# Moving two of VectorE's four hat passes to ScalarE in a deformable convolution, and reordering the start

**Profiler page.** The page is one execution under the profiler, slowest core; times in us unless marked ns, Lnnn a source line. Parts: engine busy times, 40 slices in busy tenths (PEclk is TensorE's granted clock), DMA queues, the critical chain, the costliest instruction groups (busy, mean ns, idle before and its releaser), DMA issues.

```text
span 750.8 us, 16776 instructions; the slowest of 8 cores (741.9 to 750.8 us)
## 1 busy us (share of the span) xinstructions
PE 620.8 (83%) x7097; PEld 395.4 (53%) x7097; DVE 337.6 (45%) x537; ACT 279.6 (37%) x749; POOL 43.3 (6%) x33
## 2 busy tenths in 40 slices
PE   2888999999999999999799976666667756776795
PEld 1354777777576777776775432332233323323452
DVE  5599987867559887644332211111111111111233
ACT  0235654554156444551444432222222222222331
POOL 6232011001000000000000000000000000000001
PEclk9899999999999999999999999898998799879999
DMA  8874333334408722266969999999999999999995
GB/s 229 247 194 105 86 86 86 86 95 110 93 2 225 226 58 57 58 206 211 314 246 320 342 343 343 336 323 339 349 342 332 333 341 347 343 319 338 350 346 237
DMA packets 36639, 175.34 MB, mean 234 GB/s; under 512 B 4304, under 2 KB 13904, under 8 KB 17360
## 3 DMA queue, kind: packets, MB, share of 16 engines
q1 hardware_dynamic: 34976, 172.38, 71.7%
q10 hardware_dynamic: 1584, 1.83, 0.9%
HBM read 165.54 MB, written 8.65 MB: 232 GB/s over the span
## 4 chain that ended last, share of the span: by engine, by line
PE 49%; DMA 42%; DVE 3%; issue 3%; ACT 2%; SPq 0%; DVEq 0%; POOL 0%; POOLq 0%
DMA weights<-wspec 13%; DMA hat<-wspec 10%; PE turn_ps L751 9%; PE v_ps L705 7%; PE conv_ps L772 7%; PE conv_ps L769 6%; DMA xpad<-wspec 5%; DMA pixels<-wspec 4%; DMA x<-wspec 4%; PE conv_ps L773 4%; PE l_ps L1603 4%; DMA x<-residual 4%; PE v_ps L719 3%; PE l_ps L1694 2%; DMA x<-x 2%
## 5 line engine op out<-in xcount | busy, mean ns | idle before, releaser
L1545 DVE COPY ys<-l_ps 128x256 f32<-128x256 f32 x128 | 54.4, 425 | 279.1 <-PE l_ps L1603 279.1
L1419 ACT ACTIVATE yt<-l_ps 64x32 f32<-64x32 f32 x256 | 48.9, 191 | 225.8 <-PE l_ps L1615 222.5
L372 ACT ACTIVATE samp<-turn_ps 128x512 f32<-128x512 f32 x156 | 86.5, 598 | 59.4 <-PE turn_ps L751 59.4
L569 DVE TENSOR_TENSOR outer<-rowh,hat 128x768 f32<-128x768 f32 (+1 forms) x116 | 91.7, 853 | 29.3 <-PE turn_ps L751 29.3
L751 PEld LDWEIGHTS turn_ps<-table_ident,outer 128*128 128x128 f32 x624 | 71.4, 141 | 34.8 <-issue 21.2
L751 PE MATMUL turn_ps<-table_ident,outer 128*128 128x128 f32 x624 | 84.6, 275 | 2.1 <-ACT samp L372 2.1
L1603 PE MATMUL l_ps<-weights,xs 128*16 128x256 f32 x768 | 57.8, 424 | 31.6 <-DMA weights<-wspec 31.6
L344 ACT ACTIVATE val<-v_ps 128x432 f32<-128x432 f32 (+1 forms) x86 | 42.9, 499 | 79.6 <-PE v_ps L705 77.5
L705 PE MATMUL v_ps<-samp,patch 64*64 64x144 f32 (+2 forms) x1928 | 66.9, 278 | 5.1 <-DVE val L524 3.4
L772 PE MATMUL conv_ps<-val,wcs 128*128 128x384 f32 (+1 forms) x192 | 67.9, 435 | 0.0
L705 PEld LDWEIGHTS v_ps<-samp,patch 64*64 64x64 f32 x1928 | 56.4, 133 | 16.8 <-ACT val L344 8.3
(11 more groups left out here) (158 smaller groups left out, 666.6 us busy)
## 6 DMA issues: line engine op xcount, KB each, us to landing
weights<-wspec SPq DMA_DIRECT2D x48, 1024.0 KB, 33.0
x<-wspec SPq DMA_DIRECT2D x24, 1024.0 KB, 33.9
patch<-xn_scratch SPq DMA_DIRECT2D x72, 256.0 KB, 5.1
xpad<-wspec SPq DMA_DIRECT2D x14, 1024.0 KB, 33.5
pixels<-wspec SPq DMA_DIRECT2D x14, 1024.0 KB, 33.1
hat<-wspec SPq DMA_DIRECT2D x14, 1024.0 KB, 33.5
outer<-wspec SPq DMA_DIRECT2D x14, 1024.0 KB, 32.9
pixels<-xq SPq DMA_DIRECT2D x16, 256.0 KB, 5.6
```

What stands on the lines that cost most here:

```text
L372: act.activation(samp[:, :, 4 * k:4 * k + 4, 2 * (k % 3):2 * (k % 3) + W], turn_ps[bank(i, k)][:].rearrange("p (g r c) -> p g r c", g=DG, ...
L569: return dve.tensor_tensor(dst, rows[:, :, :, None].to_broadcast([128, n, WIN, WIN]), cols[:, :, None, :].to_broadcast([128, n, WIN, WIN]) ...
L1419: act.activation(dst, src, ACT.Identity).then_inc(s_ce, 1)
L1545: dve.tensor_copy(ys[n % 3][:].rearrange("p q o -> p (q o)"), m_ps[n % 3][:, 0:256]).then_inc(s_y, 1)
```

**Timings so far.**

| stretch, us | PE | DVE | ACT | clock | GB/s moved |
|---|---|---|---|---|---|
| 20 to 30 | 8.23 | 8.65 | 2.93 | 0.77 | 256 |
| 40 to 60 | 17.33 | 19.69 | 8.20 | 1.00 | 187 |
| 60 to 80 | 17.22 | 19.46 | 13.21 | 1.00 | 83 |
| 80 to 100 | 19.88 | 17.53 | 11.96 | 1.00 | 80 |
| 120 to 140 | 19.91 | 17.18 | 10.14 | 1.00 | 122 |
| 180 to 200 | 19.69 | 16.82 | 8.10 | 1.00 | 98 |
| 220 to 240 | 19.16 | 19.11 | 13.28 | 1.00 | 166 |
| 240 to 260 | 19.91 | 17.17 | 10.15 | 1.00 | 209 |
| 320 to 340 | 19.91 | 7.06 | 10.13 | 1.00 | 203 |
| whole span, 750.8 | 620.8 | 337.6 | 279.6 | | 234 |

**Computes.**

```python
def _bilinear_gather(xg, py, px):
    y0 = jnp.floor(py); x0 = jnp.floor(px)
    wy = py - y0; wx = px - x0
    ...
    return corner(y0i, x0i, (1 - wy) * (1 - wx)) + corner(y0i, x0i + 1, (1 - wy) * wx) \
         + corner(y0i + 1, x0i, wy * (1 - wx)) + corner(y0i + 1, x0i + 1, wy * wx)

om = _grouped_conv(x, offset_w, offset_b, DG)
off = om[:, :DG * 2 * KK].reshape(B, DG, KK, 2, Ho, Wo)
mask = jax.nn.sigmoid(om[:, DG * 2 * KK:]).reshape(B, DG, KK, Ho, Wo) * 2.0
...
val = _bilinear_gather(xg, py, px) * mask[:, :, None]
out = jnp.einsum('bgckhw,ogck->bohw', val, w)
...
x = x + _L0_conv_ref(_gn(x), ...)
x = x + _L1_conv_ref(_gn(x), ...)     # rfft2, contraction with complex weights, irfft2
```

**Patch.** The absolute value and the cut of the hats go from VectorE to ScalarE (`cut`: Abs, then Relu of 1 - d, in place), except the row half of the very first chunk. The difference (`differences`) and the product with the mask (`masked`) stay on VectorE, the second now after the products of its step. ScalarE makes the cut in the middle of its copies of the turned taps. At the start the second image's moments are taken ahead of the first hats, its first five chunks are normalized from an earlier point, its statistics matmuls move forward, GpSimd takes its root ahead of the fourth chunk instead of the eighth, and two of three clock-filling matmuls among the first turns are left out.

```diff
--- before.py
+++ after.py
@@ -323,7 +323,7 @@
             pool.wait_ge(s_pow, 1)
             root(0)
             for c in range(NCH):
-                if c == NCH - 1:
+                if c == 3:
                     root(1)
                 centre(0, c)
             all_images(pool, step)
@@ -374,8 +374,11 @@
             def first_rows(n, c):
                 if c == 0:
                     act.wait_ge(s_v, 6 * n + 6)
+                    act.wait_ge(s_off, PRIME + 2 * n - 1)
+                if c == 3:
                     act.wait_ge(s_off, PRIME + 2 * n)
                 if c < 5:
                     normalize(n, c)
@@ -386,9 +389,23 @@
                 act.wait_ge(s_conv, PRIME + NCH * b)
                 act.activation(wcs[:], wcv[:], ACT.Identity, scale=rs[:, 0:1]).then_inc(s_ws, 1)
+            def cut(n, c):
+                at = PRIME + NCH * n + c
+                d = near[c % 3][:, 72 if n == c == 0 else 0:]
+                act.wait_ge(s_near, at + 1)
+                act.activation(d, d, ACT.Abs).then_inc(s_abs, 1)
+                act.wait_ge(s_abs, at + 1)
+                act.activation(d, d, ACT.Relu, bias=ones[:, 0:1], scale=-1.0).then_inc(s_min, 1)
             def first_step(b):
+                if b == 0:
+                    cut(0, 2)
                 weights_turned(b, 1, range(2))
                 scale_weights(b)
+                cut(b, 3)
                 weights_turned(b, 1, range(2, 7))
                 maps_bias(b + 1, 0)
                 weights_turned(b, 1, range(7, TAPS))
@@ -397,6 +414,7 @@
             def last_step(b):
                 weights_turned(b + 1, 0, range(3))
+                cut(b + 1, 2)
                 maps_bias(b + 1, 1)
                 weights_turned(b + 1, 0, (3,))
                 maps_sorted(b + 1, 1, 0)
@@ -412,8 +430,13 @@
                 elif prep and t == NCH:
                     last_step(b)
                 else:
-                    if t < NCH:
-                        weights_turned(b, t + 1, taps_turned(t + 1))
+                    taps = taps_turned(t + 1) if t < NCH else []
+                    weights_turned(b, t + 1, taps[:4])
+                    if t <= 4:
+                        cut(b, t + 3)
+                    elif prep and t < NCH:
+                        cut(b + 1, t - 6) if t >= 6 else None
+                    weights_turned(b, t + 1, taps[4:])
                     if t == 0:
                         scale_weights(b)
                 if prep and t == 1:
@@ -441,15 +464,20 @@
             maps_bias(0, 0)
             for i in range(2):
                 maps_sorted(0, 0, i)
+            act.wait_ge(s_const, 16 * NCONST)
+            cut(0, 0)
+            cut(0, 1)
+            for c in range(3):
+                first_rows(1, c)
             maps_bias(0, 1)
+            act.wait_ge(s_edge, 16 * NEDGE)
+            weights_turned(0, 0, range(2))
             for i in range(2):
                 maps_sorted(0, 1, i)
-            act.wait_ge(s_edge, 16 * NEDGE)
-            weights_turned(0, 0, range(TAPS))
-            act.wait_ge(s_const, 16 * NCONST)
+            weights_turned(0, 0, range(2, TAPS))
             def first_of_all(b, t, prep):
-                upper_values(0, 0, lambda c: first_rows(1, c))
+                upper_values(0, 0, lambda g: first_rows(1, g + 3))
                 act.wait_ge(s_smp, sampled(0, 0))
                 first_step(0)
@@ -541,9 +569,8 @@
                 dve.wait_ge(s_fl, 3)
                 dve.tensor_copy(fint[:], fone[:, 1:2]).then_inc(s_fl, 1)
-            def hats(n, c):
-
-                at = PRIME + NCH * n + c
+            def differences(n, c):
                 maps = omt[:, c].rearrange("p k a u -> p (k a u)")
                 dve.wait_ge(s_cp, PRIME + 4 * (2 * n + c // 4 + 1))
                 d = near[c % 3]
@@ -552,13 +579,23 @@
                 elif n > 0:
                     dve.wait_ge(s_out[2], PRIME + TILES * n - (1 if c == 0 else 0))
                 dve.tensor_tensor(d, maps[:, 0:144, None].to_broadcast([128, 144, WIN]), base, ALU.add).then_inc(s_near, 1)
-                dve.wait_ge(s_near, at + 1)
-                dve.scalar_tensor_tensor(d, d, -1.0, d, ALU.mult, ALU.max).then_inc(s_abs, 1)
-                dve.wait_ge(s_abs, at + 1)
-                dve.tensor_scalar(d, d, 1.0, -1.0, ALU.min, ALU.add).then_inc(s_min, 1)
-                dve.wait_ge(s_min, at + 1)
+            def first_rows():
+                d = near[0][:, 0:72]
+                dve.wait_ge(s_near, PRIME + 1)
+                dve.scalar_tensor_tensor(d, d, -1.0, d, ALU.mult, ALU.max).then_inc(s_pass, 1)
+                dve.wait_ge(s_pass, 3)
+                dve.tensor_scalar(d, d, 1.0, -1.0, ALU.min, ALU.add).then_inc(s_pass, 1)
+                dve.wait_ge(s_pass, 4)
+            def masked(n, c):
+                maps = omt[:, c].rearrange("p k a u -> p (k a u)")
+                dve.wait_ge(s_min, PRIME + NCH * n + c + 1)
                 dve.wait_ge(s_sig, PRIME + 4 * (2 * n + c // 4 + 1))
-                dve.scalar_tensor_tensor(rowh[c % 3][:], d[:, 0:72, :], 2.0, maps[:, 144:216, None].to_broadcast([128, 72, WIN]),
+                dve.scalar_tensor_tensor(rowh[c % 3][:], near[c % 3][:, 0:72, :], -2.0 if n == c == 0 else 2.0, maps[:, 144:216, None].to_broadcast([128, 72, WIN]),
                                          ALU.mult, ALU.mult).then_inc(s_hat, 1)
             def product(c, ky, a0, h, j0, j1):
@@ -593,14 +630,18 @@
                 if prep and t == NCH:
                     keep_scale(b + 1)
                 if t <= 4:
-                    hats(b, t + 3)
+                    differences(b, t + 3)
                 if prep and t >= 6:
-                    hats(b + 1, t - 6)
+                    differences(b + 1, t - 6)
                 for ky in range(3):
                     if t <= 6 and (t < 6 or ky > 0):
                         weights(b, t + 2, ky)
                     if prep and t >= 7:
                         weights(b + 1, t - 7, ky)
+                if t <= 4:
+                    masked(b, t + 3)
+                if prep and t >= 6:
+                    masked(b + 1, t - 6)
                 if t == 1 and prep:
                     bound(b + 1, 0)
                 if t == 2:
@@ -652,24 +693,31 @@
             keep_scale(0)
             for c in range(NCH):
                 measure(1, c)
+            moments(1)
             dve.wait_ge(s_const, 16 * NCONST)
-            hats(0, 0)
-            for ky in range(3):
-                weights(0, 0, ky)
-            moments(1)
-            hats(0, 1)
+            differences(0, 0)
+            first_rows()
+            masked(0, 0)
+            weights(0, 0, 0)
             variance(1)
+            differences(0, 1)
+            weights(0, 0, 1)
+            shift(1)
+            weights(0, 0, 2)
+            masked(0, 1)
             for ky in range(2):
                 weights(0, 1, ky)
-            shift(1)
+            differences(0, 2)
             def first_of_all(b, t, prep):
                 lower_values(0, 0, lambda g: weights(0, 1, 2) if g == 2 else None)
+                differences(0, 3)
                 keep_mean(1)
                 bound(0, 0)
-                for c in (2, 3):
-                    hats(0, c)
-                for ky in range(3):
+                masked(0, 2)
+                weights(0, 2, 0)
+                masked(0, 3)
+                for ky in range(1, 3):
                     weights(0, 2, ky)
             all_images(dve, step, first_of_all)
@@ -887,21 +935,20 @@
             pe.wait_ge(s_maps, 16 * NMAPS)
             pe.wait_ge(s_nv, NV)
             maps(0, 0)
+            group_mean(1)
             start_clock(1)
             sort_maps(0, 0)
+            group_variance(1)
+            spread_mean(1)
             pe.wait_ge(s_om, PRIME + 2)
             maps(0, 1)
-            group_mean(1)
             pe.wait_ge(s_const, 16 * NCONST)
             for k in range(2):
                 turn_weights(0, 0, k)
             sort_maps(0, 1)
             for k in range(2, TAPS):
                 turn_weights(0, 0, k)
-                if k == 2:
-                    group_variance(1)
-                    spread_mean(1)
-                if k % 3 == 2:
+                if k == 5:
                     keep_clock_up(1)
             def first_of_all(b, t, prep):
```

**Outcome.** The kernel now needs 2.4% more time.

The changed kernel took 775.42 us, the median of four runs (the kernel before 757.97 us beside it); the ratio is 1.0245, with a 95% interval of 1.0223 to 1.0268. The ratio compares only executions in which no die ran slowed down, so it isn't the quotient of the two medians. That is 18.5 us slower by the ratio. In a second comparison on another chip the ratio was 1.0239 (1.0209 to 1.0268).

The account below looks back on a forecast made before the run. TensorE was taken to set the time in layer 0's main loop, with waits for ScalarE's copies counting: 758 + 21 of stalls - 1.5 at the start = 777.6, predicted as 777.5 us, range 768 to 783.

Parts of the forecast that it names:

- the case against being slower: Layer 0's main loop: ScalarE's copies catch up without a stall, only the start counts, about 755 us; chance within 2% 0.22.
- The stall's size: Layer 0's main loop: Abs and Relu delay tap 4's copy; TensorE stands still about 2.1 us in ten steps, 21 us.
- Which steps stay free: Layer 0: step 7, whose six turned taps need copies before the cut, and the last step, with idle ScalarE time, lose nothing.
- The start: Before the main loop: fillers and value-copy waits go, the maps' second half waits on ScalarE; 1 to 2 us gained.
- The added wait of TensorE for the bias of the maps' second half: At the start: the bias waits on ScalarE behind a cut and three normalized chunks, some 4 us.
- Two fillers: At the start: two clock-filling matmuls of about 1.0 us go, counted as a gain.
- VectorE's relief: At the start: TensorE's 3.4 us of waits for VectorE's value copies go.
- What passes to the end: Layer 1 starts its weight stream as layer 0 frees the buffers, so layer 0's loss passes to the end.

**Why the prediction was right on the total, and wrong on the start.**

**The main cause: ScalarE's two new passes stand ahead of a copy that TensorE waits for.** In ten of the steps ScalarE made Abs and Relu of 1152 elements a partition (1.16 and 1.25 us) between its fourth and fifth copy of turned taps. TensorE, busy for 19.7 to 19.9 of every 20 us of the main loop before, stood still for 1.87 us in each, and a step took 18.43 us instead of 16.37. With the same work behind all copies in nine of those steps, the kernel took 1.0014 of the time of the kernel before instead of 1.0245: 17.4 us of the 18.5 us were gone. So the case against being slower, that the two passes fall into ScalarE's idle time, came true for that order and not for the one of the change. With Abs left in the middle and Relu moved to the end, the loss was 0.78 us a step and the ratio 1.0109.

**The stall's size (forecast about 2.1 us in each of ten steps, 21 us): right.** The trace gives 2.07 us a step and 20.75 us over layer 0. The price of a pass had been taken from a scaled copy of the same size, 1.26 us; Relu with its bias tile took 1.25 us and Abs without one 1.16. The Trainium skill, "ScalarE: Activation LUTs", section "What ACT_TABLE_LOAD costs", gives about (N + 335) / 1.2 ns for a pass with a bias read from a tile and 186 + 0.833 N ns with immediates. For 1152 elements that is an estimate of 1.24 and 1.15 us, and the trace agrees. The same page of the Trainium skill, section "Table sets: the hidden batching unit", says that cheap functions such as relu, identity and abs are in every set. The trace agrees too: Relu starts 0.03 us after Abs ends, and the next copy is under way at once (129.88 + 1.25 against 131.04), so no table is loaded between.

**Which steps stay free (the step that turns six taps, and the last): right.** The first image's step 7 and its last step kept their length; only ten steps grew.

**The start (forecast a gain of 1 to 2 us): wrong, it lost about 2 us.** From TensorE's first turn of weights to the second sampling it took 37.20 us instead of 35.05. The added wait of TensorE for the bias of the maps' second half was sized right (forecast some 4 us; 4.32 us against 0.18 before). Two fillers of 1.02 us went as forecast; no run took them out alone. Two things were off:

- *The clock was left out.* The forecast counted the late bias as a plain wait. TensorE idled 4.32 us there. The granted clock was 0.77 in the window from 48 to 50 us, inside the gap, and 0.50, the 1.2 GHz level, from 50 to 55 us; 16 sorting matmuls took 3.75 us instead of 2.04. With fillers in the gap and nothing else changed, the clock stayed at 1.00 and the second sampling came 1.8 us earlier after the first turn (1.5 us by the medians of the eight cores). The Trainium skill, "TensorE: Matmul & The Clock Gate", section "What's actually happening", says that the gate sets the clock by how busy TensorE has been of late and knows two rates; the trace agrees.
- *VectorE's relief was counted in full.* It was to save all 3.4 us of TensorE's waits for VectorE's copies of sampled values. It saved 1.8 us: one wait of 1.6 us stayed. VectorE now idled 6.56 us ahead, waiting for TensorE's turns, and came late to the first sampling all the same.

So the part that turned the start's gain into a loss is the early normalizing of the second image's first three chunks, which cost more than it gave. With these chunks normalized late again, the gap shrank to 2.08 us, the clock held, and the second sampling stood 34.10 us behind the first turn, 3.1 us earlier than in the changed kernel and 0.95 us earlier than before the change. Added to the kernel whose cuts stand behind all copies, this edit took the ratio from 1.0014 to 0.9973, 3.1 us.

**What passes to the end (forecast: all of it): right in kind, some 4 us short.** By the traces the stalls and the start make 20.7 + 2.2 = 22.9 us; the timed ratios, 1.0245 and 1.0239, say 18.2 to 18.5 us. The forecast had the start 3.7 us too low and nothing for this shortfall, and the two nearly cancelled: that 777.5 us stood so near the 775.4 us measured is luck.

The shortfall isn't a share of the loss. Added up in the same way (the start by the median core, the rest of layer 0 on cores without a gap ahead of layer 1), the traces and the ratios say against the kernel before:

- the change as it is: 22.6 us by the traces, 18.5 us by the ratio;
- all cuts behind the copies but one: 3.9 and 1.1 us;
- Relu alone behind them: 10.8 and 8.2 us;
- the second image's first chunks normalized late: 19.4 and 17.5 us;
- that and the moved cuts: 1.1 and -2.1 us.

So 2 to 4 us are missing whether the loss is 1 us or 23. That points at something that the kernel before pays and these five don't, though each sum rests on one profiled execution and each ratio is sure to 1 or 2 us only. What it is isn't settled. A candidate is the idle time ahead of layer 1's first matmul on the slowest core: 3.87 us before, 0.16 us in the changed kernel and 0.74 to 0.82 us in the other four. Waits of TensorE in the kernel before, 330 to 480 us:

```profile
PE l_ps L1575 <- issue: 3.9, 1, 3.9
```

The changed kernel with fillers in its start showed such a gap again (3.49 us, on its slowest core), so it can stand beside ScalarE's new passes; no run took it away by itself. In the profiled executions the spans differ by 23.7 us, since layer 1 there happened to last 3.7 us longer.

**What to carry to other kernels.**

Work moved to an engine with half its time free is priced by its place in that engine's order, not by its length: look for the copy behind it that the bottleneck engine waits for, subtract the slack (0.3 to 0.4 us here), and multiply by the steps. Put such work behind the last hand-over of the step: the same two passes cost 2.07 us a step in the middle, 0.78 us when halved, and nothing measurable at the end. A new idle gap of TensorE has to be priced with the clock after it: 4.3 us of waiting cost another 1.8 us here, and a gap of 2.1 us cost nothing more on some cores and 1.0 to 1.6 us on others.

**What the runs showed of the hardware that was not expected.**

- A gap of 4.32 us on TensorE brought the granted clock to 0.50, from 50 to 55 us. One of 2.08 us in the same place left it at 1.00 on all eight cores with the second image's first chunks normalized late; with the cuts moved as well it did so on four cores and was followed by 0.50 on the other four, where sorting took 2.21 to 3.66 us instead of 2.04. The length of the gap alone doesn't tell which; the cause is open.
- Abs took 1.16 us and Relu with a bias tile 1.25 us on the same 128x1152 tile. VectorE had taken 1.36 us for the first of these passes (its own difference pass takes 1.35 us) and 0.76 us for the second: the cut alone is cheaper there.
- GpSimd's subtraction of the means took 1382 ns in the mean, against 1600 ns before, while VectorE had 31 us less to do. No run tested whether the one follows from the other.
